# A recommendation model's forward pass: which weight splits go through PSUM, where feature blocks are turned, and the last tile's third layer in column halves

## The diff under test

- Only the first seven pieces are split through PSUM; the four after them are split from SBUF: ScalarE writes `high`, VectorE subtracts it from the weights. The wait for splits ahead of the first turn of layer 1 covers seven pieces, and the first tile's layer 2 waits for each piece of `w2` where it first uses it. Splits 7 to 10 stand later in the order of ScalarE and VectorE.
- All tiles have the same places for features and grams. Group 1 moves from layer 1 into layer 2, so VectorE's copy of it comes behind its first `a1l`.
- Behind layer 3 group 7 is turned ahead of layer 3's own turn, with group 6.
- In tile 0, the dense product of index 6 moves from ahead of the last two groups to behind the last gram; its sum on VectorE moves behind the pair sums.
- The last tile's layer 3 is done as 48 products of 256 columns into two banks instead of 24 of 512; the turn of the first half stands among the products of the second, and the turn of the second half among layer 4's.

```diff
--- before.py
+++ after.py
@@ -47,11 +47,11 @@
 
 
 PRODUCTS_1, PRODUCTS_2, PRODUCTS_3 = 6 * PAIR_CHUNKS, 6 * M1, 3 * M2
-FEATURES_1 = [{8: [0]}, {2: [0], 17: [1]}, {2: [0], 17: [1]}, {}]
-FEATURES_2 = [{2: [1], 20: [2], 32: [3]}, {16: [2], 26: [3], 46: [4]}, {16: [2], 26: [3], 46: [4]}, {}]
-FEATURES_3 = [{2: [4], 16: [5]}, {10: [5]}, {10: [5]}, {}]
-GRAMS_2 = [{8: 0, 38: 1}, {4: 0, 32: 1}, {4: 0, 32: 1}, {}]
-GRAMS_3 = [{22: 2}, {16: 2}, {16: 2}, {}]
+FEATURES_1 = [{6: [0]}] * 3 + [{}]
+FEATURES_2 = [{3: [1], 18: [2], 28: [3], 46: [4]}] * 3 + [{}]
+FEATURES_3 = [{10: [5]}] * 3 + [{}]
+GRAMS_2 = [{10: 0, 34: 1}] * 3 + [{}]
+GRAMS_3 = [{16: 2}] * 3 + [{}]
 FIRST_COLUMNS = 2 * SET_BLOCKS
 
 
@@ -59,9 +59,10 @@
 TURN_2 = PRODUCTS_2 // 2 + 6
 TURN_2B = 6
 TURNS = 5
+LAST_TURN = 7
 
 SPLITS = [("w2", 0), ("w2", 1), ("w2", 2), ("w1", 0), ("w1", 1), ("w1", 2)] + [("w2", k) for k in range(3, M1)] + [("w3", k) for k in range(0, M2, 2)]
-MID_SPLITS = PAIR_CHUNKS + M1
+MID_SPLITS, SPLITS_12 = 7, PAIR_CHUNKS + M1
 SPLITS_1 = 1 + SPLITS.index(("w1", 2))
 
 COLS = {}
@@ -274,15 +275,15 @@
             sp.dma_start(w1d[:], wt1[PAIRS:PAIRS + E, :]).then_inc(w1d_in, 16)
             load_to_split(1)
             sp.dma_start(bt1[:], bass.AP(tensor=rows_in.tensor, offset=rows_in.offset + ROW1, ap=[[0, P], [1, TOP[1]]])).then_inc(bt1_in, 16)
-            for n in range(2, MID_SPLITS):
+            for n in range(2, SPLITS_12):
                 sp.wait_ge(w_in[n - 2], 16)
                 load_to_split(n)
             sp.wait_ge(gathered[0][NG - 1], 16 * GROUP_BLOCKS[NG - 1])
             sp.dma_start(bc[:], bass.AP(tensor=rows_in.tensor, offset=rows_in.offset, ap=[[0, P], [1, N_ROWS]])).then_inc(rows_sem, 16)
-            for n in range(MID_SPLITS, len(SPLITS)):
-                if n == MID_SPLITS + 1:
+            for n in range(SPLITS_12, len(SPLITS)):
+                if n == SPLITS_12 + 1:
                     sp.wait_ge(rows_sem, 16)
-                elif n > MID_SPLITS + 1:
+                elif n > SPLITS_12 + 1:
                     sp.wait_ge(w_in[n - 2], 16)
                 load_to_split(n)
             sp.wait_ge(w_in[len(SPLITS) - 1], 16)
@@ -432,6 +433,8 @@
                     if n == TURN_2:
                         turn(t, 2)
                     h, k, part = n // (3 * M1), n % (3 * M1) // 3, n % 3
+                    if t == 0 and h == 0 and part == 0:
+                        pe.wait_ge(w_lo, 1 + SPLITS.index(("w2", k)))
                     cols = slice(h * HALF2, (h + 1) * HALF2)
                     if h == 0 and k % 4 == 0 and part == 0:
                         pe.wait_ge(a1_hi, 2 * t + k // 4 + 1)
@@ -462,6 +465,33 @@
                     last = pe.matmul(mp[:, 0, :], a[:, k, :], w[:, k, :], start=(n == 0), stop=(n == PRODUCTS_3 - 1))
                 last.then_inc(l3_ready, 1)
 
+            def last_layer_3(t):
+
+                for half in range(2):
+                    for h in range(2):
+                        for n in range(PRODUCTS_3 // 2):
+                            if half == 0 and h == 1 and n == 0:
+                                turn(t, 3)
+                            if half == 1 and h == 1 and n == LAST_TURN:
+                                last_turn(t, 0)
+                            k, part = 4 * half + n // 3, n % 3
+                            if h == 0 and n == 0:
+                                pe.wait_ge(a2_hi, 2 * t + half + 1)
+                            if h == 0 and n == 2:
+                                pe.wait_ge(a2_lo, 2 * t + half + 1)
+                            a, w = ((a2h, w3h), (a2h, w3l), (a2l, w3h))[part]
+                            last = pe.matmul(gp[:, 2 + h, 0:TOP[3] // 2], a[:, k, :], w[:, k, h * 2 * P:(h + 1) * 2 * P],
+                                             start=(half == 0 and n == 0), stop=(half == 1 and n == PRODUCTS_3 // 2 - 1))
+                        if half == 1:
+                            last.then_inc(l3_ready, 1)
+
+            def last_turn(t, h):
+
+                pe.wait_ge(raw_ready, TURNS * t + 4 + h + 1)
+                for c in range(2):
+                    last = pe.transpose(tp[:, h, c * P:(c + 1) * P], raw[:, 0, (2 * h + c) * P:(2 * h + c + 1) * P], ident[:])
+                last.then_inc(turned, 1)
+
             def layer_4(t):
 
                 if t == 0:
@@ -469,6 +499,8 @@
                 for k in range(M3):
                     if t < TILES - 1 and k == 0:
                         pe.wait_ge(a3_ready, t + 1)
+                    if t == TILES - 1 and k == 2:
+                        last_turn(t, 1)
                     if t == TILES - 1 and k % 2 == 0:
                         pe.wait_ge(a3_ready, t + 1 + k // 2)
                     last = pe.matmul(mp[:, 1, 0:TOP[4]], a3[:, k, :], w4[:, k, :], start=(k == 0), stop=(k == M3 - 1))
@@ -492,10 +524,10 @@
             transpose_features(0, 5)
             dense_products(5)
             grams(0, 2)
-            dense_products(6)
             transpose_features(0, 6)
             transpose_features(0, 7)
             grams(0, 3)
+            dense_products(6)
             dense_products(7)
             transpose_pairs(0)
             for t in range(TILES - 1):
@@ -503,20 +535,15 @@
                 layer_2(t)
                 layer_3(t)
                 transpose_features(t + 1, 6)
+                transpose_features(t + 1, 7)
                 turn(t, 4)
-                transpose_features(t + 1, 7)
                 grams(t + 1, 3)
                 layer_4(t)
                 transpose_pairs(t + 1)
             t = TILES - 1
             layer_1(t)
             layer_2(t)
-            layer_3(t)
-            for h in range(2):
-                pe.wait_ge(raw_ready, TURNS * t + 4 + h + 1)
-                for c in range(2):
-                    last = pe.transpose(tp[:, h, c * P:(c + 1) * P], raw[:, 0, (2 * h + c) * P:(2 * h + c + 1) * P], ident[:])
-                last.then_inc(turned, 1)
+            last_layer_3(t)
             layer_4(t)
             pe.wait_ge(logits_ready, TILES)
             pe.transpose(mp[:, 0, 0:P], logits[:], ident[:]).then_inc(logits_turned, 1)
@@ -586,19 +613,21 @@
             features(0, 2)
             split_hi(4)
             features(0, 4)
-            for n in range(5, 8):
-                split_hi(n)
+            split_hi(5)
+            split_hi(6)
             features(0, 6)
+            split_hi(7)
+            pairs_out(0)
             split_hi(8)
-            pairs_out(0)
             split_hi(9)
-            split_hi(10)
             for t in range(TILES - 1):
                 for n in range(PRODUCTS_1):
                     for g in FEATURES_1[t].get(n, ()):
                         if g % 2 == 0:
                             features(t + 1, g)
                 layer_1_hi(t, 0)
+                if t == 0:
+                    split_hi(10)
                 for n in range(PRODUCTS_2):
                     if n == TURN_1B:
                         layer_1_hi(t, 1)
@@ -742,15 +771,14 @@
             features(0, 5)
             split_lo(5)
             dense_products_out(5)
-            dense_products_out(6)
             split_lo(6)
-            split_lo(7)
             features(0, 7)
             turn_sums(0)
+            dense_products_out(6)
             dense_products_out(7)
+            pairs_lo(0)
+            split_lo(7)
             split_lo(8)
-            pairs_lo(0)
-            split_lo(9)
             for t in range(TILES - 1):
                 for n in range(PRODUCTS_1):
                     for g in FEATURES_1[t].get(n, ()):
@@ -758,12 +786,14 @@
                             features(t + 1, g)
                     if n == PRODUCTS_1 // 2:
                         layer_1_sum(t, 0)
-                        if t == 0:
-                            split_lo(10)
                 layer_1_lo(t, 0)
+                if t == 0:
+                    split_lo(9)
                 layer_1_sum(t, 1)
                 for n in range(PRODUCTS_2):
                     if n == TURN_1B:
+                        if t == 0:
+                            split_lo(10)
                         layer_1_lo(t, 1)
                         if t == 0:
                             for k in range(11, 14):
@@ -798,9 +828,9 @@
             for h in range(2):
                 layer_2_sum(t, h)
                 layer_2_lo(t, h)
-            ve.wait_ge(l3_ready, t + 1)
             for h in range(2):
-                ve.tensor_tensor(raw[:, 0, 2 * h * P:2 * (h + 1) * P], mp[:, 0, 2 * h * P:2 * (h + 1) * P],
+                ve.wait_ge(l3_ready, t + h + 1)
+                ve.tensor_tensor(raw[:, 0, 2 * h * P:2 * (h + 1) * P], gp[:, 2 + h, 0:TOP[3] // 2],
                                  bc[:, ROW3 + 2 * h * P:ROW3 + 2 * (h + 1) * P], ALU.add).then_inc(raw_ready, 1)
             last_layers(t)
```

## The program it belongs to

```python
# dense_x (512, 13), cat_idx (512, 26), 26 tables of 12500 x 128; all float32
fm = emb_table[jnp.arange(26)[None, :], cat_idx]          # 512 x 26 x 128
h = relu(dense_x @ Wd1 + bd1)                             # 13 -> 512
h = relu(h @ Wd2 + bd2)                                   # -> 256
dense = relu(h @ Wdf + bdf)                               # -> 128
Z = concatenate([fm, dense[:, None, :]], axis=1)          # 512 x 27 x 128
S = einsum('bie,bje->bij', Z, Z)
x = concatenate([S[:, iu, ju], dense], axis=-1)           # 351 pairs + 128
x = relu(x @ Wt1 + bt1)                                   # -> 1024
x = relu(x @ Wt2 + bt2)                                   # -> 1024
x = relu(x @ Wt3 + bt3)                                   # -> 512
x = relu(x @ Wt4 + bt4)                                   # -> 256
return sigmoid(x @ Wo + bo)
```

## The kernel as it stood

| what | value |
|---|---|
| time, median of 3 runs | 183.69 us (182.89 to 184.95) |
| the profiled execution | 183.06 us, span 181.3 us, mean granted clock 0.991 |
| TensorE busy | 160.9 us (89%) |
| weight loads (overlap) | 113.8 us (63%) |
| VectorE / ScalarE busy | 71.2 us (39%) / 58.8 us (32%) |
| GpSimd busy | 101.6 us (56%) |
| one weight load of layer 2 (PEld L441), one copy of features (DVE L682), means | 189 ns, 423 ns |
| chain that ended last | PE 66%, DVE 10%, POOL 10%, issue 5%, ACT 4%, DMA 4% |
| TensorE from 50.0 to 80.7 us | 29.03 of 30.70 us |
| from 80.7 to 116.2 us | 33.34 of 35.50 us |
| from 116.2 to 151.2 us | 32.83 of 35.00 us |
| from 151.2 to 168.5 us | 17.25 of 17.30 us |
| from 168.5 to 181.3 us | 9.11 of 12.80 us |

### One profiled run, no edit

How to read it: one execution, slowest core, us unless ns; L and a number is a source line. 1 busy time by engine, 2 the same in 40 slices (tenths; PEclk the granted TensorE clock), 3 DMA queues, 4 the chain that set the end, 5 groups by cost and what they waited for, 6 DMA issues and landing times.

```text
span 181.3 us, 3791 instructions
## 1 busy us (share of the span) xinstructions
PE 160.9 (89%) x1657; PEld 113.8 (63%) x1657; DVE 71.2 (39%) x131; ACT 58.8 (32%) x97; POOL 101.6 (56%) x111
## 2 busy tenths in 40 slices
PE   2999997648699999789899997898999978999983
PEld 1334454334478788567687876676878766788851
DVE  5014258759657612271413122624211255321311
ACT  3375597684746311222111112321112031201110
POOL 4777777777778777777777777777770000000000
PEclk9999999987999999999999999999999999999999
DMA  2997879649853121221212222212220000000000
GB/s 76 313 391 240 213 259 299 220 149 309 291 174 141 45 60 45 62 57 48 58 50 55 57 48 62 55 46 62 48 57 14 0 4 0 0 0 4 0 0 0
DMA packets 6674, 18.18 MB, mean 100 GB/s; under 512 B 2309, under 2 KB 2441, under 8 KB 6530
## 3 DMA queue, kind: packets, MB, share of 16 engines
q1 hardware_dynamic: 3330, 11.12, 18.6%
q0 software_dynamic: 3328, 6.82, 13.9%
HBM read 17.93 MB, written 0.00 MB: 99 GB/s over the span
## 4 chain that ended last, share of the span: by engine, by line
PE 66%; DVE 10%; POOL 10%; issue 5%; ACT 4%; DMA 4%; DVEq 0%
PE mp L441 25%; PE mp L462 13%; POOL rows L311 10%; PE mp L412 8%; PE gp L376 6%; PE tp L420 5%; PE gp L366 4%; DVE xb L688 3%; DMA rows<-in_emb,row_of 3%; PE mp L347 2%; DVE w2l L660 2%; ACT tp L532 2%; PE gp L388 1%; DVE raw L721 1%; PE mp L474 1%
## 5 line engine op out<-in xcount | busy, mean ns | idle before, releaser
L311 POOL DMA_INDIRECT rows<-in_emb,row_of x104 | 100.7, 969 | 33.2 <-issue 29.3
L441 PE MATMUL mp<-w2h,a1l 128*128 128x512 f32 x64 | 26.4, 413 | 1.2 <-DVE a1l L704 1.2
L441 PE MATMUL mp<-w2l,a1h 128*128 128x512 f32 x64 | 26.0, 406 | 0.0
L441 PE MATMUL mp<-w2h,a1h 128*128 128x512 f32 x64 | 25.7, 401 | 0.0
L543 ACT COPY zt<-gp 128x512 f32<-128x512 f32 x16 | 9.4, 585 | 40.3 <-PE gp L366 40.2
L366 PE MATMUL gp<-ident,rows 128*128 128x128 f32 x104 | 16.7, 275 | 4.1 <-DMA rows<-in_emb,row_of 4.1
L366 PEld LDWEIGHTS gp<-ident,rows 128*128 128x128 f32 x104 | 12.8, 140 | 10.0 <-DMA rows<-in_emb,row_of 6.0
L376 PEld LDWEIGHTS gp<-zt 128*32 128x32 f32 x1024 | 11.4, 112 | 8.9 <-issue 8.5
L710 DVE TENSOR_TENSOR raw<-mp,bc 128x512 f32<-128x512 f32 x8 | 5.5, 692 | 27.4 <-PE mp L441 27.4
L376 PE MATMUL gp<-zt 128*32 128x27 f32 x1024 | 13.4, 197 | 2.7 <-DVE zt L682 2.7
L660 DVE TENSOR_TENSOR w2l<-w,tp 128x1024 fp32r<-128x1024 f32 x8 | 9.7, 1218 | 14.8 <-ACT tp L532 14.8
(11 more groups left out here) (71 smaller groups left out, 205.3 us busy)
## 6 DMA issues: line engine op xcount, KB each, us to landing
w<-in_wt SPq DMA_DIRECT2D x13, 512.0 KB, 5.0
rows<-in_emb,row_of POOLq DMA_INDIRECT x104, 3.1
w<-in_wt SPq DMA_DIRECT2D x3, 468.0 KB
bc<-in_rows SPq DMA_DIRECT2D x1, 1024.0 KB, 5.1
wd_sb<-in_wd SPq DMA_DIRECT2D x1, 512.0 KB, 3.5
w1d<-in_wt SPq DMA_DIRECT2D x1, 512.0 KB, 6.9
bt<-in_rows SPq DMA_DIRECT2D x1, 512.0 KB, 9.5
wdf_sb<-in_wdf SPq DMA_DIRECT2D x1, 128.0 KB, 3.2
```

Of the source, the lines that this page charges most:

```text
L311: pool.indirect_dma_start(out=rows[:, n % RING, :], out_offset=None, in_=emb.rearrange("c v e -> (c v) e"), in_offset=bass.IndirectOffsetO ...
L441: last = pe.matmul(mp[:, h, :], a[:, k, :], w[:, k, cols], start=(k == 0 and part == 0), stop=(k == M1 - 1 and part == 2))
```

## Measured

Run time went down by 3.0%.

| | before | after |
|---|---|---|
| median of 10 runs | 184.15 us (182.89 to 187.37) | 178.38 us (177.79 to 178.92) |
| ratio | | 0.9695 (95%: 0.9667 to 0.9723) |
| profiled execution, span | 183.06, 181.3 us | 177.24, 175.4 us |
| mean granted clock of it | 0.991 | 0.990 |

The kernel is 3.05% faster. Medians are of all executions; ratios leave out those in a slower state, in which one and the same kernel takes some per cent longer.

A forecast was written before the change was run, and what follows sets the result against it. The prediction took TensorE to bound the kernel from 50 us on. Its terms, 2.7 + 1.2 + 0.2 - 0.2 = 3.9 us, led from 183.69 to 179.8, stated as 180.0 us, 8 times in 10 between 178.5 and 182.3.

The forecast's parts named there:

- The tile ends: Between layer 3's sum and the next tile's layer 1: turning group 7 first starts each gram 0.9 us earlier, 2.7 us in all.
- a1l ahead of the feature copy: Layer 2 of tiles 1 and 2: copying group 1 behind a1l removes a TensorE wait of 0.61 us each, 1.2 us.
- The start: First tile up to its layer 2: changed waits and delays together give 0.2 us gained, from 1.2 gained to 1 lost.
- Two dense products between the last gram and the turn of the pairs: First tile, ahead of layer 1: these products make layer 1 begin up to 1.2 us later.
- The wait for the splits: First tile: TensorE's wait of 1.62 us for w2l goes.
- the second turn: Layer 1, first tile: VectorE's two splits between the first sums delay it by 0.8 us minus what the first saves.
- The end: Last tile's layer 3 and layer 4: costlier narrow products against overlapped work, 0.2 us lost in sum.
- a product of 256 columns: Last layer 3: each takes 0.13 to 0.145 us, so 48 cost 0.6 to 1.3 us more than 24 wide ones.
- the overlap of sum, turn and relu: Last layer 3 and half of layer 4: running these beside products returns about 0.7 us.

## Review

### Why the forecast had the direction and the mechanism right, and three terms too small

**Main cause.** The time went from 184.15 to 178.38 us mainly because TensorE no longer waits for VectorE at the tile ends, where the last gram (pair product) hung on the copy of the last feature group, and inside layer 2, where a product hung on `a1l`, the low part of the activations. Each of these two changes alone in the kernel before gave 1.9 and 1.6 us by the ratio, 3.5 of the 5.6 us. In the traces of the whole change the tile ends give 2.65 of the 5.8 us, layers 1 to 3 of tiles 1 and 2 give 1.61, the first tile 1.28, and the end 0.30. The forecast summed to 3.9 us; the 1.9 us that it lacks are about 1.1 in the first tile, 0.4 at `a1l` and 0.5 at the end. With 178.38 us the result fell just below the forecast's range of 178.5 to 182.3 us.

**The tile ends: right.** The forecast said that the last gram of a tile waited for the copy of group 7, which stood behind layer 3's turn, and that turning the group first would give 0.9 us three times, 2.7 in all. Measured were 2.65 us. With this exchange alone in the kernel before, the three stretches shrank by 2.16 us and the time by 1.9 us by the ratio (184.66 to 182.97, ratio 0.9895, interval 0.9838 to 0.9952). The gram itself started 0.9 us sooner at each of the three ends there (1.33 to 1.34 us behind layer 3's sum instead of 2.23), which is the forecast's mechanism to the digit; half a microsecond went again between the gram's start and VectorE's work on it, and why is not shown. In the whole change the first of the three grams started 1.52 us behind the sum, because it had to wait for gathered rows.

**a1l ahead of the feature copy: right, a quarter too small.** The forecast took the wait of 0.61 us in the profile's row, twice, 1.2 us. Measured were 1.61 us, and with the new places of features and grams alone 1.47 us in the trace and 1.6 us in the time by the ratio (184.66 to 182.83, ratio 0.9915, interval 0.9871 to 0.9959). The row was read too literally. The idle time ahead of a product counts from the modelled end of the one before it, some 0.40 us after its start, but the next product would have started after 0.235 us. From start to start the gap before was 1.01 us (86.46 to 87.47), so the wait cost 0.77 us each time, 1.5 in all.

**The start: the term that was off most, mostly by luck.** The forecast gave 0.2 us, with a range from 1.2 us gained to 1 us lost; the trace has 1.28 us. Its steps:

- Two dense products between the last gram and the turn of the pairs would cost up to 1.2 us. They took 3.32 us, for the most part at half the clock, and the stretch from group 7's turn to layer 1 grew by 0.58 us, from 5.77 to 6.35. With one of them put back it took 5.36 us, but that trace had the full clock there, and the time shows no difference (178.55 against 178.38 us). The cost is there in kind; how much of it is the product's place and how much the clock is open.
- Group 7's rows were turned 0.95 us earlier. That is chance and not the change: with the last gather instruction of tile 0 ending at the same time within 0.2 us, the turn scatters over the traces from 37.57 to 38.79 us, and those two are kernels with the same splits.
- The wait for the splits goes (1.69 us less from layer 1 to layer 2), and the second turn waits 0.68 us for VectorE: forecast 1.62 and 0.8. Both held.

So in this pair of traces most of the excess of the start over its forecast, 0.95 of 1.1 us, is in the landing of rows; without it the start would have given 0.3 us, close to the 0.2 forecast. Over the other traces the first tile differs by more, and the clock is mixed in. Layer 3's sum of tile 0 began at 74.23, 75.55 and 76.28 us in the three kernels with the old splits, mean 75.35, and at 72.95 to 73.54 us, mean 73.24, in the four with the new ones complete: 2.1 us apart. But the two latest of the old ones had a granted clock of 0.50 up to 48 us, through most of layer 1 (first product of layer 1 to that of layer 2 7.93 and 8.22 us instead of 6.98), and the kernel with four low parts left out, which had the same, began at 74.98 us. Whether the old splits make such stretches more frequent is not shown.

**What the forecast did not see.** The four splits from SBUF hold up GpSimd. A gather instruction takes 0.94 us, but in the trace of the whole change five of the eight gathers that overlapped a subtraction with both inputs in SBUF (two bare touches of 0.02 us not counted) took 1.15 to 1.97 us; of the thirteen that overlapped one with an input in PSUM none took over 0.95 us. With these four subtractions cut to a few columns the long ones vanished up to 56 us, and the last gather of tile 1 (the 52nd) ended at 70.01 us instead of 71.1 to 72.3 in the four traces that have them. That kernel took 1.4 us less than the whole change by the ratios (0.9617, interval 0.9531 to 0.9703, against 0.9695), which the intervals do not separate.

Before the change only the w3 splits did this: the 52nd gather ended at 70.67 us, its rows landed by about 73.3 if they took the 2.65 us of the chain after (an estimate), and group 7 was turned only at 75.47. Now the sum is earlier and the rows later, and TensorE waits for them: 0.32 us in the whole change. With the rearranged splits alone in the kernel before, layer 3's sum of tile 0 came 0.92 us earlier, but the stretch behind it took 6.99 us instead of 6.43, and the time did not change measurably (184.08 against 184.66 us, ratio 0.9986, interval 0.9939 to 1.0032). That this contention returned more than half of the gain there is read from one trace.

The Trainium skill says on the page "SBUF — State Buffer", in the section "SBUF: two separate sides", that VectorE and GpSimd share a port pair as an exclusive lock, also when the VectorE instruction has two SBUF inputs, then only against a GpSimd instruction that reads SBUF. The traces agree in that only this kind lengthens gathers; the subtractions themselves took 1.22 us with a neighbour or without.

**The end: wrong sign, small.** The forecast put a product of 256 columns at 0.13 to 0.145 us and so 0.6 to 1.3 us on 48 of them, let the overlap of sum, turn and relu return 0.7, and so lost 0.2 us in all. Both terms were off, in opposite directions. The products took 0.1175 us from start to start, half of the 0.235 us of 512 columns, with a new weight load ahead of each: 48 took 5.7 us without the turns between, 24 had taken 5.6. The step that failed is the allowance of some 0.02 us a product over half the time of a wide one, for which the forecast had no row. The overlap was worth 0.3 us and not 0.7: from layer 2's last sum to the end of the span it took 12.46 us, against 12.75 before and 12.76 in the kernel with the old layer 3 put back, and layer 4's second half now waits 0.47 us for ScalarE. The timing of that kernel, 178.38 us, does not resolve 0.3 us.

**What stays open.** By their ratios the parts measured alone give 1.9, 1.6 and 0.3 us, 3.8 in sum, and by the trace the end adds 0.3, against 5.6 us by the ratio of the whole. Their intervals, each 0.8 to 1.1 us to either side, cover the difference, but the parts may also help each other. And the gain of the start is 1.3 us in one pair of traces, 2.1 us in the means of all, and 0.3 us (at most 1.1) in the time of the splits alone, where tile 0's end gave back 0.56 us. No run settles its size.

### What to carry to other kernels

When several engines follow one order of places, look at each wait of the bounding engine for the copy that stands behind something it does not need; moving one line of the order was worth about 2 us here. Read the cost of a wait from start to start, not from the idle time in the row. When an operand moves from PSUM to SBUF on VectorE, look for a GpSimd instruction beside it, and ask how much slack the gathers have once everything else is earlier.

### What the runs showed of the hardware

- A float32r product of 128 x 128 weights costs 0.1175 us with 256 columns and 0.235 us with 512, each with its own weight load. The load's row says 0.19 us, more than the 0.1175 between two starts, and yet it adds nothing.
- A subtraction of 128 x 1024 float32 takes VectorE 1.22 us with one input in PSUM (mean 1,218 ns) and with both in SBUF (1,222 ns); only the second kind lengthens GpSimd's gathers beside it.
- The low stretch of the granted clock at the start differs between executions. Windows of 2 us show 0.50 at 40 to 42 us in the traced execution of the kernel before and of the whole change, from 42 to 48 us with group 7's exchange alone, from 40 to 48 us with the new places alone, and at 34 to 36 us with the splits alone. Ahead of it TensorE had been idle for more than half of the time, mostly waiting for rows: from 34 to 38 us it was busy for 1.8 of 4 us in the kernel before and 1.7 in the whole change. Where the stretch fell into layer 1 in a kernel with the old splits, layer 1's first to layer 2's first product took 7.93 and 8.22 us instead of 6.98. The Trainium skill's page "TensorE: Matmul & The Clock Gate", Part 1, says that how many products of a kernel's warm-up run at the low clock varies from run to run; these traces show the like for a stretch in the middle of the start.
